# Layer norm, routing and the head of the retention in one kernel: rows and transposes kept on chip

## The diff under test

The normalised rows (xn) and their transposes (in s_all) stay on chip; xn_d and xnT_d are gone. VectorE keeps the moments, the reciprocal and a shift; two tiles of each group are normalised by GpSimd, two by ScalarE. The gate's logits are taken up four groups at a time. The choice of the experts is made in two halves of 32 tiles, the first inside the layer norm, and so are slot(-1, 0) and slot(-1, 1). Positions of rows and tiles are worked out on GpSimd, and its 128 sends follow one another, each from xn with four extra words (token, first choice, two weights), from which VectorE works out the target row and the weight per expert tile. The gate product still has eight columns; its buffer is 128 wide, zeroed. The expert weights are loaded once the positions are known.

```diff
-    xn_d = dram("xn_d", (TOK, DM))
-    xnT_d = dram("xnT_d", (P, TOK))
...
-        gwT = sb("gwT", [P, NE])
+        gwT = sb("gwT", [P, P])
...
-        x4, xn4, xT4 = place(LB, LG, DM), place(LB, LG, DM), place(LB, LG * P)
...
+        xn = place(NT, ROW)
+        place = places(xall)
+        x4 = place(XB, LG, DM)
...
+            def ln_load(n):
+                b = n % XB
+                if n >= XB:
+                    eng.wait_ge(sem("normalised"), n - XB + 1)
+                    eng.wait_ge(sem("late_normalised"), n - XB + 1)
+                eng.dma_start(x4[:, b], by_tile(x)[:, n * LG:(n + 1) * LG, :]).then_inc(sem(f"x_in{b}"), 16)
...
-                eng.dma_start(by_tile(xn_d)[:, ds(n * LG, LG), :], xn4[:, b]).then_inc(sem(f"xn_stored{b}"), 16)
...
-                eng.dma_start(xnT_d[:, ds(n * LG * P, LG * P)], xT4[:, b]).then_inc(sem(f"xn_T_stored{b}"), 16)
...
-                eng.dma_start(xin[:, q], xnT_d[:, ds(q * 2 * P, 2 * P)]).then_inc(sem(f"xn_T_in{q}"), 16)
...
-                    eng.dma_start(rows[:, par, :, k, 0:DM], by_tile(xn_d)[:, ds(2 * m, 2), :]).then_inc(sem(f"rows_in{par}"), 16)
...
+                eng.wait_ge(sem("xn_T_kept"), q // 2 + 1)
+                eng.dma_start(xin[:, q], s_all[:, 2 * q:2 * q + 2, :].rearrange("p a d -> p (a d)")).then_inc(sem(f"xn_T_in{q}"), 16)
...
-                eng.tensor_copy(sidx[:, par], posu[:, ds(2 * n, 2)].rearrange("p a k -> p (a k)")).then_inc(sem("rows_complete"), 1)
...
+                for t in range(2, LG):
+                    ins = eng.tensor_scalar(xn[:, n * LG + t, 0:DM], x4[:, n % XB, t], bmv[:, n, t, 0:1], rstd4[:, n, t:t + 1], ALU.subtract, ALU.mult)
+                ins.then_inc(sem("normalised"), 1)
...
+            for k, oh in enumerate((oh1, oh2)):
+                step(eng.tensor_tensor(ra[:], rank[:], oh[:], ALU.mult))
+                step(eng.tensor_tensor(tr4[:], ra[:, :, 0:4], ra[:, :, 4:8], ALU.add))
+                step(eng.tensor_tensor(tr2[:], tr4[:, :, 0:2], tr4[:, :, 2:4], ALU.add))
+                step(eng.tensor_tensor(posf[:, :, k], tr2[:, :, 0], tr2[:, :, 1], ALU.add))
...
+            for t in range(NT):
+                for k in range(TOPK):
+                    j = TOPK * t + k
+                    if j >= SB:
+                        eng.wait_ge(sem(f"rows_sent{j % SB}"), 16 * (j // SB))
+                    eng.indirect_dma_start(xs_d, bass.IndirectOffsetOnAxis(ap=posu[:, t, k:k + 1], axis=0),
+                                           xn[:, t, :], None).then_inc(sem(f"rows_sent{j % SB}"), 16)
...
+            def late_normalise(n):
+                eng.wait_ge(sem(f"x_in{n % XB}"), 16 * (n // XB + 1))
+                eng.wait_ge(sem("ln_shift"), n + 1)
+                for t in range(2):
+                    ins = eng.activation(xn[:, n * LG + t, 0:DM], x4[:, n % XB, t], ACT.Identity, bias=nshift[:, n, t:t + 1], scale=rstd4[:, n, t:t + 1])
+                ins.then_inc(sem("late_normalised"), 1)
+            def keep_transposed(n):
+                eng.wait_ge(sem("xn_turned"), n + 1)
+                eng.activation(s_all[:, n * LG:(n + 1) * LG, :].rearrange("p a d -> p (a d)"), BS[n % 2][:], ACT.Copy).then_inc(sem("xn_T_kept"), 1)
...
+            def shift(n):
...
-                    ins = eng.tensor_scalar(xn4[:, b, t], x4[:, b, t], bmv[:, par, t, 0:1], rstd4[:, par, t:t + 1], ALU.subtract, ALU.mult)
...
-            def choose():
-                eng.wait_ge(sem("logits_kept"), NLN)
-                bc = lambda a: a.rearrange("p (t o) -> p t o", o=1).broadcast_to([P, NT, NE])
-                rev = T("rev").rearrange("p (o e) -> p o e", o=1).broadcast_to([P, NT, NE])
-                step(eng.tensor_reduce(m1[:], logits[:], AX.X, ALU.max))
...
-            def route():
...
+                eng.scalar_tensor_tensor(nshift[:, n], bmv[:, n, :, 0], -1.0, rstd4[:, n], ALU.mult, ALU.mult).then_inc(sem("ln_shift"), 1)
...
-            slot(-1, 0)
-            choose()
-            slot(-1, 1)
-            rank_rows()
...
+            for n in range(NLN):
+                shift(n)
+                if n + 2 < NLN:
+                    stats(n + 2)
+                    moments(n + 2)
+                if n == 7:
+                    projections()
+                if n >= LG + 1 and n % LG == 1:
+                    gate_out(n // LG - 1)
+                if n == 10:
+                    first_choice(0)
+                if n == 12:
+                    second_choice(0)
+                if n == EARLY:
+                    eng.wait_ge(sem("step_tables"), 16)
+                    slot(-1, 0)
+                if n == EARLY + 3:
+                    slot(-1, 1)
+            gate_out(NLN // LG - 1)
+            first_choice(1)
+            second_choice(1)
             slot(-1, 2)
-            route()
             slot(-1, 3)
-            tile_experts()
-            for q in range(QPS):
+            slot(0, 0)
...
-                eng.tensor_scalar(yi[:, b], mt[:, b, :, 0], float(TOPK * TOK), None, ALU.add).then_inc(sem("dest_kept"), 1)
+                eng.tensor_scalar(chosen[:, b, :, 1], mt[:, b, :, 1], tmr[:, ds(g, 1)], None, ALU.is_equal).then_inc(sem("choice_marked"), 1)
+                eng.tensor_scalar(chosen[:, b, :, 0], mt[:, b, :, 1], tmr[:, ds(g, 1)], None, ALU.not_equal).then_inc(sem("choice_marked"), 1)
+                eng.wait_ge(sem("choice_marked"), 2 * (g + 1))
+                eng.tensor_scalar(slot_row[:, b], chosen[:, b, :, 1], float(TOK), float(TOPK * TOK), ALU.mult, ALU.add).then_inc(sem("row_shifts"), 1)
+                eng.tensor_tensor(wpair[:, b], chosen[:, b], mt[:, b, :, 2:4], ALU.mult).then_inc(sem("row_shifts"), 1)
+                eng.wait_ge(sem("row_shifts"), 2 * (g + 1))
+                eng.tensor_tensor(yi[:, b], slot_row[:, b], mt[:, b, :, 0], ALU.add).then_inc(sem("dest_kept"), 1)
+                eng.tensor_tensor(weight[:, b], wpair[:, b, :, 0], wpair[:, b, :, 1], ALU.add).then_inc(sem("weight_kept"), 1)
...
-                    ins = mm(BS[2 + par][:, t * NE:(t + 1) * NE], xT4[:, b, t * P:(t + 1) * P], gwT[:], start=True, stop=True)
+                    o = (n % LG * LG + t) * NE
+                    ins = mm(BS[2 + j % 2][:, o:o + NE], s_all[:, n * LG + t, :], gwT[:, 0:NE], start=True, stop=True)
...
+            turn_rows(0)
+            eng.wait_ge(sem("gate_w"), 1)
+            for n in range(NLN):
+                if n + 1 < NLN:
+                    turn_rows(n + 1)
+                logit(n)
+                if n == 5:
+                    turn_weights()
+                if n == EARLY - 1:
+                    eng.wait_ge(sem("projections"), 1)
+                    slot(-1, 0)
+                if n == EARLY + 2:
+                    slot(-1, 1)
...
+            slot(-1, 3)
+            eng.wait_ge(sem("counts_kept"), 1)
+            mm(BST[:, 0:NE], ones[0:NT, :], cnt[:], start=True, stop=True).then_inc(sem("totals"), 1)
+            eng.wait_ge(sem("totals_kept"), 1)
+            slot(0, 0)
```

More of the change, by code:

```diff
@@ L25 @@
 LB = 4
+XB = 8
+EARLY = 11
+SB = 8
 NLN = NT // LG
@@ L157, in moe_retention @@
         bwo = sb("bwo", [P, DM])
-        stage = sb("stage", [P, NE, WROW])
+        stagef = sb("stagef", [P, NE * WROW])
+        stage = stagef[:].rearrange("p (e w) -> p e w", e=NE)
         zero = sb("zero", [P, ES, ROW])
@@ L166, in moe_retention @@
         place = places(work)
-        x4, xn4, xT4 = place(LB, LG, DM), place(LB, LG, DM), place(LB, LG * P)
[L169 to L172, removed]
+        xn = place(NT, ROW)
+        place = places(xall)
+        x4 = place(XB, LG, DM)
+        bst = sb("bst", [P, NLN, LG, 6])
+        bmv = sb("bmv", [P, NLN, LG, 2])
+        std4 = sb("std4", [P, NLN, LG])
+        rstd4 = sb("rstd4", [P, NLN, LG])
+        nshift = sb("nshift", [P, NLN, LG])
         logits = sb("logits", [P, NT, NE])
-        oh1, oh2, ra, rb = (place(NT, NE) for _ in range(4))
+        place = places(stagef)
+        oh1, oh2, ra, rb, picked, rank = (place(NT, NE) for _ in range(6))
+        tr4, tr2 = place(NT, 4), place(NT, 2)
+        tri4, tri2 = place(NE, 4), place(NE, 2)
         m1 = sb("m1", [P, NT]); m2 = sb("m2", [P, NT]); mr = sb("mr", [P, NT])
-        ew = sb("ew", [P, NT]); den = sb("den", [P, NT])
-        cnt = sb("cnt", [NT, NE]); cm = place(NT, NE)[0:NT]
+        mr2 = sb("mr2", [P, NT])
+        ew = sb("ew", [P, NT]); den = sb("den", [P, NT]); odds = sb("odds", [P, NT])
+        cnt = sb("cnt", [NT, NE]); cm = place(NT, NE)[0:NT]; tot = sb("tot", [P, NE])
         tiles = sb("tiles", [P, NE]); first = sb("first", [P, NE]); last = sb("last", [P, NE])
@@ L203, in moe_retention @@
         rnT = sb("rnT", [P, 2 * P])
-        rows = sb("rows", [P, 2, 2, TOPK, ROW])
-        sidx = sb("sidx", [P, 2, 2 * TOPK], u32)
+        tcmp = sb("tcmp", [P, NET, NE]); tc4 = sb("tc4", [P, NET, 4])
         place = places(work)
@@ L214, in moe_retention @@
         yb = place(EB, ES, DM)
-        mt = sb("mt", [P, EB, ES, 2])
```

(205 more changed lines are left out.)

209 lines of the change are left out of this document (74 added, 135 removed).

## The program it belongs to

```python
xn = _layernorm(x)                                  # (x - mean) / sqrt(var + 1e-5), per row
Q, K, V = (einsum('bsd,hud->bshu', xn, W) for W in (WQ, WK, WV)); Q, K = xpos_rotate(Q), xpos_rotate(K)
R = einsum('bhij,bjhd->bihd', einsum('bihd,bjhd->bhij', Q, K) * decay_mask, V)
s = group_norm(R, gamma, beta, 16) @ WO
logits = xn @ gate_w.T + gate_b                     # 8192 x 8
top_w, sel = top_k(logits, 2); rw = softmax(top_w)
h = gelu(einsum('th,ehf->tef', xn, w1) + b1, approximate=False)
y = einsum('tef,efh->teh', h, w2) + b2
g = silu(einsum('te,teh->th', combine(sel, rw), y)) # only the two chosen experts count
out = x + s * g
```

## The kernel as it stood

| what | us |
|---|---|
| time, median of three executions | 698.62 |
| the three executions | 682.47, 698.62, 702.19 |
| the profiled execution, its own time | 693.11 |
| the profiled execution, span in the trace | 691.3 |
| first layer-norm instruction on the chain of waits | 14.22 |
| last turned group kept by ScalarE | 56.68 to 57.29 |
| first projection of the retention starts | 61.60 |
| choice of the experts starts on VectorE | 65.83 |
| slot(0, 0) begins on TensorE | 103.12 |
| first turning of sorted rows (third stage begins) | 362.21 |
| last expert matmul begins | 633.28 |

### Profiler output for the unedited kernel

One profiled execution on the slowest core, in us unless ns is written; L12 is line 12 of the kernel. 1 busy time (PEld: TensorE's weight loads), 2 busy tenths in 40 slices (PEclk: granted clock), 3 DMA queues, 4 the chain that ended last, 5 costly groups with the idle time before them and its releaser, 6 DMA issues.

```text
span 691.3 us, 24485 instructions
## 1 busy us (share of the span) xinstructions
PE 555.5 (80%) x8812; PEld 486.1 (70%) x8812; DVE 411.2 (59%) x1027; ACT 315.9 (46%) x862; POOL 305.5 (44%) x358
## 2 busy tenths in 40 slices
PE   1996568877999879999768999999999999998000
PEld 0895356756777657777647999999999999998000
DVE  2995588776999969999951323333333243332376
ACT  0332235444656636656624454544544545444121
POOL 2000000551677766676601565656655665655100
PEclk9999989887999999999978999999999999999555
DMA  7994013286333333332252777777777777772698
GB/s 231 280 303 156 9 41 97 76 239 153 106 99 105 106 90 105 108 111 72 73 171 77 246 241 238 249 254 232 257 244 242 244 250 247 248 231 94 181 313 234
DMA packets 129902, 121.87 MB, mean 176 GB/s; under 512 B 15398, under 2 KB 113201, under 8 KB 129728
## 3 DMA queue, kind: packets, MB, share of 16 engines
q1 hardware_dynamic: 117120, 100.49, 47.1%
q0 software_dynamic: 8704, 17.06, 7.5%
q10 hardware_dynamic: 4032, 3.67, 1.9%
HBM read 46.77 MB, written 32.83 MB: 115 GB/s over the span
## 4 chain that ended last, share of the span: by engine, by line
PE 68%; DVE 9%; issue 9%; ACT 7%; DMA 5%; SPq 2%; POOL 0%; DVEq 0%; POOLq 0%; ACTq 0%
PE bank L1106 18%; PE bank L1097 18%; PE bank L984 6%; PE bank L999 5%; ACT qz L466 3%; DMA work<-y_d 3%; PE bank L962 3%; PE bank L945 3%; PE bank L1018 3%; PE bank L971 3%; PE bank L1087 2%; ACT qk L460 2%; PE bank L936 2%; DVE work L631 1%; PE bank L907 1%
## 5 line engine op out<-in xcount | busy, mean ns | idle before, releaser
L409 POOL DMA_INDIRECT y_d<-work,yi x144 | 140.2, 974 | 136.8 <-DVE work L845 105.0
L392 POOL DMA_INDIRECT xs_d<-rows,sidx x128 | 127.8, 998 | 58.3 <-issue 31.0
L1106 PE MATMUL bank<-work 128*128 128x128 f32 x1152 | 140.5, 275 | 0.5 <-DVE work L840 0.5
L1097 PE MATMUL bank<-work 128*128 128x256 f32 x576 | 138.2, 383 | 2.8 <-ACT work L550 2.4
L840 DVE TENSOR_TENSOR work<-bank,work 128x256 f32<-128x256 f32 x72 | 30.6, 425 | 183.6 <-PE bank L1106 183.6
L1106 PEld LDWEIGHTS bank<-work 128*128 128x128 f32 x1152 | 134.4, 192 | 0.8 <-DVE work L840 0.7
L1097 PEld LDWEIGHTS bank<-work 128*128 128x128 f32 x576 | 105.0, 192 | 15.1 <-issue 2.7
L550 ACT ACTIVATE work<-bank,work 128x256 f32<-128x256 f32 x288 | 112.8, 481 | 0.4 <-PE bank L1097 0.4
L466 ACT ACTIVATE qz<-bank,tab 128x256 f32<-128x256 f32 x128 | 50.2, 475 | 97.2 <-PE bank L971 97.2
L543 ACT ACTIVATE work<-bank 128x256 f32<-128x256 f32 x72 | 27.7, 384 | 136.7 <-PE bank L1087 136.7
L783 DVE TENSOR_TENSOR xall<-bank,tab 128x512 f32<-128x512 f32 x128 | 79.1, 679 | 0.0
(11 more groups left out here) (120 smaller groups left out, 749.0 us busy)
## 6 DMA issues: line engine op xcount, KB each, us to landing
work<-stage SPq DMA_DIRECT2D x72, 578.0 KB, 3.6
work<-xs_d SPq DMA_DIRECT2D x72, 132.0 KB, 3.1
rows<-xn_d SPq DMA_DIRECT2D x64, 128.0 KB
work<-y_d SPq DMA_DIRECT2D x32, 256.0 KB, 4.3
work<-in_x SPq DMA_DIRECT2D x16, 256.0 KB, 3.7
xn_d<-work SPq DMA_DIRECT2D x16, 256.0 KB, 3.3
xnT_d<-work SPq DMA_DIRECT2D x16, 256.0 KB, 3.2
xall<-in_x SPq DMA_DIRECT2D x16, 256.0 KB, 3.6
```

What stands on the lines that cost most here:

```text
L392: eng.indirect_dma_start(xs_d, bass.IndirectOffsetOnAxis(ap=sidx[:, par, j:j + 1], axis=0), rows[:, par, a, k, :], None).then_inc(sem(f"ro ...
L409: eng.indirect_dma_start(y_d, bass.IndirectOffsetOnAxis(ap=yi[:, b, s:s + 1], axis=0), yb[:, b, s, :], None, bounds_check=TOPK * TOK - 1, ...
L1097: mm(BS[c][:, par * ET:(par + 1) * ET], wb[:, b, c * P:(c + 1) * P], xT[:, par], start=True, stop=True).then_inc(sem("layer1"), 1)
L1106: ins = mm(bank[:, s * DM:(s + 1) * DM], hT[:, par, c, s * P:(s + 1) * P], wb[:, b, W1W + c * DM:W1W + (c + 1) * DM], start=(c == 0), stop ...
```

## Timing with the edit

New time over old: 1.056, so slower.

The changed kernel took 727.67 us (median of 10 executions, 721.51 to 733.15) against 696.96 us (10 executions, 682.47 to 707.90): 1.056 times the time before, interval [1.047, 1.066]. It is slower by about 31 us: the fastest execution after is 14 us above the slowest before. The ratios here set fast executions against fast ones, those within 1.5% of their kernel's fastest, and so are not the quotients of the medians.

The account below looks back on a forecast made before the run. The head was paced by the layer norm, the retention bound by TensorE and VectorE, experts by TensorE, the last stage by DMA. From 698.6 us, 22 us off the head gave 676 us; predicted 675 us, range 655 to 693.

Parts of the forecast that it names:

- The retention itself ... I expect these unchanged: Retention, bound by TensorE and VectorE: no change in time expected, as for the TensorE-bound expert stage and DMA-bound last stage.
- 22 us off the path: Head of the kernel: the full pipeline begins near 81 us in place of 103.12 us, 22 us less.
- The layer norm was to end near 63 us: Head: about 40 us of layer norm on TensorE, starting some 4 us earlier, plus about 10 us of early slots and weight turning.
- The sum: Head: TensorE's 27.4 us of gate product and 17.7 us of turning, overlapping a little, taken as about 40 us.
- The second half of the choice of the experts: Head, after the layer norm: half the choice, an estimated 5 us from the 9 us between 65.83 and 74.72.
- the two remaining slots: Head, before the full pipeline: slot(-1, 2) and slot(-1, 3), about 13 us together.
- The routing and the sends on GpSimd: Beside the retention: GpSimd's routing and its sends should end long before the retention does.
- The added operations per expert tile: Expert stage: the extra small operations per expert tile fit into VectorE's idle time.
- The way to the other side that the forecast named: GpSimd's work slows retention slots about 1 us each, late sends delay experts: 32 us lost, about 709 us; slower 0.07.

## Looking back

### Why the prediction was wrong

The forecast was 675 us (655 to 693), faster; measured were 727.67 us, slower by 31 us. It held that the layer norm and the routing in front would shrink and that the retention, bound by TensorE and VectorE, would stay as it was.

**The step that failed first: "The retention itself ... I expect these unchanged".** It grew from 259.3 to 296.9 us. The main cause of the slower kernel is TensorE's instruction fetching. The program is counted here in pieces of 256 instructions, one packet of the instruction queue each (0.56 MB came in 34 packets, 16.5 KB a packet). The change altered the code ahead of the retention's loop and so moved the loop, unchanged itself, from instructions 2877 to 4603 (which touch seven pieces) to 2953 to 4679 (which touch eight). After, 34 instruction packets arrived between 185 and 335 us, before 9, and TensorE stood still, with no releaser in the profile ("issue"), for 3.1 to 3.6 us at each branch back of the loop and for about 1 us at further places. With the loop moved back into seven pieces by 33 tiny matmuls in TensorE's idle time, and all of the change kept, the kernel took 682.69 us: 45.0 us less (the kernel before took 696.56 us beside it and 696.96 us beside the changed kernel), with a retention of 251.4 us and 2 packets in the same stretch. With the kernel before moved into eight pieces by 76 semaphore increments, and nothing of the change in it, it took 739.19 us in place of 696.34 us. The same move by 76 increments on the changed kernel left the loop in eight pieces and the time at 741.99 us.

The Trainium skill, page "Runtime: NRT & Kernel Launch", section "Instruction fetch mechanics", says that "Branching breaks sequential prefetch", and that a taken branch to a target outside the current two-page window costs a fetch before execution can go on. The wait at the branch back agrees with it; with seven pieces the runs differ from it, since a branch back over six of them went without a wait and with 2 packets in 150 us, and the measurement decides. Why eight do not stay, when the room of 2048 instructions that the same section gives TensorE would just hold them, no run here shows.

**A wait costs more than its length.** In the changed kernel a turn of the loop took 38.7 us, with the loop in seven pieces 30.1 us, so 8.6 us less. The waits for "issue" from 200 to 320 us, three turns, sum to 10.4 + 3.8 + 2.6 + 2.4 = 19.2 us, or 6.4 us a turn. The rest goes with the clock: over the five turns the granted clock was 0.88 against 1.00, and the same matmuls were busy for 156.6 us against 138.4 us. After the 3.09 us wait, 37 score matmuls took 1.54 us (42 ns each) at a granted clock of 0.58, against 64 in 1.21 us (19 ns each) at 1.00 in the next slot: a part of the time at 1.2 GHz in place of 2.4.

**The second step that failed: "22 us off the path" in front.** The first full slot of the retention, slot(0, 0), was to begin at 81 us; it began at 97.3 us, against 102.9 us before, so the head gained 5.6 us. The layer norm was to end near 63 us and its last gate product ended at 76.1 us. The sum counted TensorE's work and took it to be filled without a gap. The work was about as forecast, 49.2 us, but it was spread over 60.6 us, and 10.6 us of the gaps were waits for GpSimd's tiles. VectorE gives out the reciprocal that each of the 16 groups of rows is normalised with, and between two groups it does slots that fill the retention's pipeline, with waits for TensorE in them: in slot(-1, 1) alone it was away from 58.6 to 69.8 us while GpSimd waited 10.0 us for the last group. Putting slot(-1, 0) and slot(-1, 1) one group later, beside the loop in seven pieces, brought slot(0, 0) 2.75 us sooner, and then ScalarE's part of the slot held up the same group. No run breaks down the other gaps. The second half of the choice of the experts (76.5 to 82.0 us) took 5.6 us for the forecast 5; the two remaining slots took 15 us for 13.

**What held, and what only looks so.** With the loop in seven pieces the kernel took 682.69 us, which lies in the forecast's range, but not by the forecast's sum. Between the profiled executions of that kernel and of the kernel before, 679.1 and 691.3 us, the head gave 5.0 us and the retention 7.9 us, while the rest took 0.6 us more. The retention's part is at least partly a weakness of the kernel before: it fetched its loop again in one turn, and the turn that ends with the wait at 240.8 us and the next took 33.8 and 33.0 us, the three other turns of the five 29.7 to 30.4 us. So the head's gain reaches the end, but it is about 5 us and not 22; and the fastest executions of the kernel before, 682.47 and 684.88 us, lie about as low as the median of this one. The routing and the sends on GpSimd run beside the retention and end long before it (last send at 294.8 of 394.1 us). The added operations per expert tile fit: VectorE was busy for 129 us in 266 us of the expert stage, before for 89 us in 274 us, and the time from its start to the end was 328.6 us in place of 329.1. The way to the other side that the forecast named, GpSimd slowing VectorE and late sends, was not the one: VectorE's masking of the scores took 677 ns a piece against 678 ns before, and a turn that began 41 us after the last send still took 35.5 us for 29.7.

### What to carry to other kernels

When a stage that nobody touched gets slower, look for waits on "issue" that return once in each turn of a loop, and count the instruction queue's packets in that stretch: changed code ahead of a loop moves the loop. Here a loop on TensorE that touched seven pieces of 256 instructions stayed loaded, but for one turn of the kernel before, and one that touched eight was fetched again in every turn. So it pays to place a long loop such that it touches one piece fewer. And where several engines work through groups in order, an engine that hands out a small value for the others must not go into a long chain with waits between two groups.

### What the runs showed of the hardware

A single semaphore increment in TensorE's program held it for about 0.15 us: 130 of them in TensorE's idle time took 19.7 us, 76 took 11.5 us. The 33 tiny matmuls, 66 matmul passes in the trace, took 1.80 us and are the cheaper filling by far. GpSimd's normalising of a 128 by 128 tile took 790 ns, against 342 ns on VectorE before and a mean of 484 ns on ScalarE.

The kernel before fetched again too, in one of its turns, though its loop touches seven pieces: 9 packets between 185 and 335 us and the wait of 3.65 us at 240.8 us. That its executions spread from 682 to 708 us may come from such turns; no run shows it.
